# Graph attention: the pass over plain counts and the first head's masked pass, interleaved tile by tile

## The diff under test

TensorE's body of a product is put in a function, `product(it, u, t)`, unchanged but for one thing: the wait for the eviction of unit n - 2 stands ahead of a unit's first tile. The order of the calls is new. TensorE takes plain tiles 0 to 3 alone, then plain tile 4, masked tile 0, plain tile 5, masked tile 1, and so on; after plain tile 19 and masked tile 15 come masked tiles 16 to 19 of the first head, and then the second head's 20 tiles as before. Both halves of PSUM are then open at once. No other engine's code is changed.

```diff
+                def product(it, u, t):
+                    n = it * (GRP + 1) + u
+                    if n >= 2 and t == 0:
+                        pe.wait_ge(evicted, n - 1)
...
+                LEAD = 4
                 for it in range(IT):
-                    g = it // NB
-                    for u in range(GRP + 1):
-                        n = it * (GRP + 1) + u
-                        if n >= 2:
-                            pe.wait_ge(evicted, n - 1)
+                    for t in range(NT + LEAD):
+                        if t < NT:
+                            product(it, 0, t)
+                        if t >= LEAD:
+                            product(it, 1, t - LEAD)
+                    for u in range(2, GRP + 1):
                         for t in range(NT):
-                            if u == 0:
-                                k = it * NT + t
-                                pe.wait_ge(plain_a, k + 1)
...
+                            product(it, u, t)
```

More of the change, by code:

```diff
@@ L2335, in _ @@
             def _(pe):
-                for it in range(IT):
-                    g = it // NB
-                    for u in range(GRP + 1):
-                        n = it * (GRP + 1) + u
-                        if n >= 2:
-                            pe.wait_ge(evicted, n - 1)
-                        for t in range(NT):
-                            if u == 0:
-                                k = it * NT + t
-                                pe.wait_ge(plain_a, k + 1)
[L2346 to L2356, removed]
@@ new lines, in product @@
+                def product(it, u, t):
+                    n = it * (GRP + 1) + u
+                    if n >= 2 and t == 0:
+                        pe.wait_ge(evicted, n - 1)
+                    if u == 0:
+                        k = it * NT + t
+                        pe.wait_ge(plain_a, k + 1)
+                        side, done = plain[:, k % ARING, :], used_plain
+                        moving = X[it // NB][:, t, :, 2 * DA:4 * DA]
+                    else:
+                        k = it * GRP * NT + (u - 1) * NT + t
+                        pe.wait_ge(masked, k + 1)
+                        side, done = S[:, k % RING, :], used
+                        moving = X[it // NB][:, t, u - 1, :]
+                    for q in range(TB):
+                        mm = pe.matmul(ps[:, n % 2 * TB + q, 0:PW], side[:, q * P:(q + 1) * P], moving,
+                                       start=(t == 0), stop=(t == NT - 1))
+                    mm.then_inc(done, 1)
```

## What the kernel has to compute

```python
    x = h @ W                      # 2500 x 64
    el = x @ Wl.T                  # one number per node and head
    er = x @ Wr.T
    e = el[src] + er[dst]
    e = jnp.exp(jax.nn.leaky_relu(e, negative_slope=0.2))
    rowsum = jax.ops.segment_sum(e, src, num_segments=N)
    w = e / jnp.maximum(rowsum, EPS)[src]
    heads = [jax.ops.segment_sum(w[:, hd:hd + 1] * x[dst], src, num_segments=N) for hd in range(H)]
    out = jnp.stack(heads, axis=1)
    out = jax.nn.elu(out + b)
```

## The kernel as it stood

| | us |
|---|---|
| Median of 3 runs (2622.18 to 2624.77) | 2622.64 |
| The profiled execution's own time | 2628.58 |
| Its span | 2626.9 |
| The attention loop, first mask to end of the last | 1814.21 to 2177.18 |
| TensorE (PE) busy over the span | 1981.1 (75%) |
| VectorE (DVE) busy over the span | 1519.6 (58%) |
| ScalarE (ACT) busy over the span | 1120.7 (43%) |

### One profiled run, no edit

One profiled execution on the slowest core, in us unless ns is written; L12 is line 12 of the kernel. 1 busy time (PEld: TensorE's weight loads), 2 busy tenths in 40 slices (PEclk: granted clock), 3 DMA queues, 4 the chain that ended last, 5 costly groups with the idle time before them and its releaser, 6 DMA issues. The chain is left out here.

```text
span 2626.9 us, 39157 instructions
## 1 busy us (share of the span) xinstructions
PE 1981.1 (75%) x12688; PEld 1587.2 (60%) x12689; DVE 1519.6 (58%) x2752; ACT 1120.7 (43%) x2100; POOL 392.4 (15%) x339
## 2 busy tenths in 40 slices
PE   4888879747929538837796489745999995699997
PEld 2455545436905327733395489725888884488887
DVE  7987761344360356652245555367999995355554
ACT  0468860015330127721153367423443331377674
POOL 1000000012010016730000377422000000011010
PEclk9999989958959868978898599866999996699999
DMA  1235463000023025644200445321233220000001
GB/s 49 101 154 207 200 227 126 17 17 17 1 86 121 4 95 150 181 134 161 73 1 7 137 158 171 104 83 48 89 97 97 70 68 13 14 13 24 24 13 40
DMA packets 133360, 222.59 MB, mean 85 GB/s; under 512 B 17565, under 2 KB 98973, under 8 KB 133075
## 3 DMA queue, kind: packets, MB, share of 16 engines
q1 hardware_dynamic: 122119, 190.51, 21.3%
q0 software_dynamic: 11088, 30.03, 3.8%
HBM read 146.27 MB, written 74.24 MB: 84 GB/s over the span
## 5 line engine op out<-in xcount | busy, mean ns | idle before, releaser
L837 PE MATMUL g_ps<-g_at,g_y 128*128 128x512 f16 x1170 | 261.9, 386 | 123.9 <-DMA g_at<-counts_t_high 118.3
L1957 DVE TENSOR_TENSOR e_h_low<-x_feat,e_h_high 128x512 fp32r<-128x512 f32 (+1 forms) x240 | 169.6, 709 | 245.1 <-ACT e_h_high L1882 245.1
L2243 DVE SCALAR_TENSOR_TENSOR att_masked<-dinv_row,att_thr,x_feat 128x512 fp32r<-128x512 f32 x400 | 277.2, 747 | 31.8 <-PE att_ps L2354 23.6
L837 PEld LDWEIGHTS g_ps<-g_at,g_y 128*128 128x128 f16 x1170 | 115.7, 99 | 267.9 <-DMA g_at<-counts_t_high 119.6
L1881 ACT ACTIVATE x_feat<-e_hps,e_b 128x512 f32<-128x512 f32 (+1 forms) x240 | 177.9, 741 | 202.2 <-issue 99.7
L2354 PE MATMUL att_ps<-att_xl_parts,att_masked 128*128 128x260 f32 x1600 | 230.0, 294 | 25.7 <-DVE att_masked L2243 23.1
L2354 PEld LDWEIGHTS att_ps<-att_xl_parts,att_masked 128*128 128x128 f32 x1600 | 203.4, 189 | 51.3 <-DVE att_masked L2243 40.4
L478 DVE TENSOR_TENSOR hot_key<-o_tok,dinv_row x240 | 195.4, 814 | 0.0
L526 PE MATMUL count_ps<-hot_key,hot_lo 128*128 x960 | 177.1, 309 | 18.5 <-DVE hot_key L478 13.6
L1824 PE MATMUL e_yps<-e_w_high,e_h_high 128*128 128x256 f32 (+1 forms) x640 | 182.9, 286 | 2.2 <-DVE e_h_low L1957 2.2
L1824 PE MATMUL e_yps<-e_w_high,e_h_low 128*128 128x256 f32 (+1 forms) x640 | 181.6, 284 | 0.0
(11 more groups left out here) (472 smaller groups left out, 4698.7 us busy)
## 6 DMA issues: line engine op xcount, KB each, us to landing
g_at<-counts_t_high SPq DMA_DIRECT2D x12, 2560.0 KB
x_feat<-counts_high SPq DMA_DIRECT2D x40, 640.0 KB, 4.1
e_w_in<-in_L_ffn_W SPq DMA_DIRECT2D x35, 512.0 KB, 4.0
e_w_in<-in_L_ffn_expert_w SPq DMA_DIRECT2D x56, 256.0 KB, 3.5
counts_t_high<-turn_high SPq DMA_DIRECT2D x20, 640.0 KB, 4.6
counts_t_low<-turn_low SPq DMA_DIRECT2D x20, 640.0 KB, 5.9
counts_high<-count_row SPq DMA_DIRECT2D x20, 640.0 KB, 2.9
counts_low<-count_row SPq DMA_DIRECT2D x20, 640.0 KB, 4.1
```

The source lines that it names most:

```text
L837: pe.matmul(ps[:, k, :], y2[:, part, s, k * P:(k + 1) * P], at[:, b % 2, :, s, :], start=(s == 0 and part == 0), stop=False, skip_group_ch ...
L1957: dve.tensor_tensor(h_parts[i][1][:, v % 2, f, 0:w], h_sb[i][:, f, 0:w], h_parts[i][0][:, v % 2, f, 0:w].bitcast(F32), ALU.subtract).then_ ...
L2243: dve.scalar_tensor_tensor(S[:, n % RING, :], EL[:, it % 2, u - 1, :], thr[:, t, h:h + 1], A[:, t, :], ALU.is_gt, ALU.mult).then_inc(maske ...
```

## On the chip

Faster: a run takes 0.89% less time than it did.

| us | before | changed |
|---|---|---|
| Median | 2623.14 (4 runs) | 2599.53 (4 runs, 2598.30 to 2602.75) |
| Ratio | | 0.9911, 95% interval 0.9894 to 0.9928 |
| Profiled execution | 2628.58 | 2598.30 |
| Loop, first mask to end of the last | 362.97 | 340.0 (1808.00 to 2148.01) |

The prediction was 2601 us, with 2597 to 2609 as its range. The medians differ by 23.6 us. The two profiled executions differ by 30.3, of which 23.0 lie in the loop. Another 6.2 us lie ahead of it (the first mask starts at 1808.00, against 1814.21), in phases whose code is the same in both.

What follows compares the result with a forecast made beforehand. VectorE bounds the loop, but for 2.07 us an iteration of waiting on TensorE's order. Gains 2.7 + 18.6 + 1.0 = 22.3 us take the median 2622.64 to 2600.3, or 2601.3 without the slow stretch: forecast 2601, range 2597 to 2609.

Steps and rivals of the forecast that it cites:

- The ring wait: Iterations 1 to 9: VectorE's wait at mask 13 on a full ring goes, 2.07 us each, 18.6 us in all.
- Iteration 0: First iteration, without `finish`: the ring still fills, but VectorE waits 2.1 us in place of 4.83, gain 2.7 us.
- The slow stretch: Around 1990.60, clock granted at 0.60: a late TensorE uses its slack, gain 1.0 us, perhaps nothing in other executions.
- The added wait: First masked product now waits for the previous iteration's eviction right behind plain tile 4; just in time, taken as nothing.
- Alternating: TensorE switching between plain and masked products: costs nothing (29.0 us an iteration), at most 31.6 us, hidden under VectorE's 34.66.
- Rival A: TensorE is the bound, by its summed weight loads, and the time stays 2622.6 us; chance 4%.
- Rival B: Each of 31 changes between rings an iteration costs TensorE a 0.2 us wake: gain 11 us, 2611.6 us; chance 6%.
- Rival C: TensorE's clock falls in the loop and the kernel gets slower, 2636 us with half of a period slow; chance 3%.
- TensorE was to wait for masks more than before: Sign named for the loop: TensorE's waits for VectorE's masks grow, all in the second head; no size given.

Runs made afterwards that it cites:

- The short rings: The ring of masks cut from 13 slots to 8, in the order of before (2672.1 us) and in the changed order (2606.2 us).
- the changed kernel once more: The changed kernel timed again, unaltered, beside the kernel before on one chip: median 2600.84 us, ratio 0.9908.
- the one with 20 products added: Changed kernel with the second head's first product done twenty times more an iteration: 2645.8 us.
- lead 0: Changed kernel with no plain tiles taken by TensorE ahead of the first alternating pair, in place of four: 2601.4 us.
- lead 12: Changed kernel with twelve plain tiles taken by TensorE ahead of the first alternating pair, in place of four: 2599.6 us.
- the one with 10 products added: Changed kernel with the second head's first product done ten times more, 40 added matmuls an iteration: 2605.2 us.
- the ring of 8: Changed kernel with 8 slots in the ring of masks in place of 13: 2606.2 us.

## Review

### Why the prediction was right

The mechanism was right: VectorE was the bound but for a wait on a full ring, and the new order takes that wait away. The sum was 22.3 us, and the loop gave 23.0, of which some 0.6 are a difference of TensorE's clock between the two profiled executions and not the change's (iteration 0 below). By its steps:

- *The ring wait, 9 x 2.07.* The period was to be 34.66 us and is 34.655. Eight periods give 16.6 us, the ninth the same. The short rings show that it was the ring, the leads that only m0's place matters.
- *Iteration 0, 4.83 to 2.1, gain 2.7.* The one term that was off: VectorE waited 1.1 us, in five short waits and not one long one, and lost its overlap five times, 1.5 in all, a gain of 3.3. m15 was to be done 20.5 us after the first mask's start, and was at 19.9 (1828.08 less the wake of 0.2). The step that gave too much was the first six products: 5.4 us in the trace of before, 4.7 here (p0's load starts 0.58 us behind the first mask, p5's 5.28), as the clock reached its full rate sooner. Windows of the changed kernel (columns as Rows 1):

```profile
1807.00:1811.00 4.00, 2.42 (x11) 2.43 (x12) 3.00 (x5) 2.94 (x6) 0.56 (x1) 0.50 0.00 0
1811.00:1813.00 2.00, 2.00 (x12) 2.00 (x12) 2.00 (x4) 1.54 (x3) 0.00 (x0) 0.57 0.00 0
1813.00:1827.00 14.00, 14.00 (x118) 14.00 (x117) 13.25 (x20) 7.74 (x13) 0.00 (x0) 1.00 0.05 10
...
1973.00:1976.00 3.00, 3.00 (x15) 3.00 (x15) 3.00 (x6) 0.00 (x0) 0.00 (x0) 0.52 0.50 162
```

  The 0.57 of the second row puts the rise at 1812.7, 4.7 us after the first mask; by the 0.52 of the earlier trace rows it was at about 1820.2 before, 6.0 us after. The new order doesn't explain it: the changed kernel once more had its rise after 4.5 us and the one with 20 products added after 4.6, but lead 0, lead 12, both rings of 8 and the one with 10 products added after 6.0 to 6.1. The kernel before with the early rise would have had m0 done, and its loop over, some 0.6 us sooner as well (an estimate from its product starts), so like for like the gain is 22.4 us. Lead 0's 0.6 us over the changed kernel, and 0.6 of the 2.0 and 3.8 us of lead 12 and the ring of 8, may be the clock's too.
- *The slow stretch, 1.0.* Its like came again, in the last row above: from 1973 to 1976 the clock was granted at 0.52, half of its full rate, behind a stretch in which TensorE waited for masks. It cost nothing, as the eight periods around it are even. That is the prediction's "a late TensorE eats its 5.7 us of slack", seen. Whether the executions that were not profiled had such a stretch is not known.
- *The added wait, nothing.* m0 started 2.49 us behind the border, p5 at 3.01, 0.1 later than reckoned. Without any cover (lead 0) TensorE loses 2.6 us an iteration and the loop at most 0.6 in all.
- *Alternating, nothing.* 0.483 us a product, the lower of the two bounds.
- *Rival A*, TensorE as the bound by the sum of its weight loads, falls, by the 23 us gained and by the 40 added matmuls an iteration that cost nothing in the steady part. The Trainium skill's rule, in "Perfetto Trace Analysis", section "Identifying the Most-Contended Engine", ranks the engines the wrong way round here, 124% against 93%; the section names the share of peak arithmetic beside the weight loads, which the prediction left out and which isn't worked out here. *Rival B*, a wake at each change of ring (31 in an iteration, and one more at its border, which the prediction doesn't count), falls with 0.483. *Rival C*, the clock, had its slow stretch and no second one in the steady part, and the slack took it.

One sign that the prediction gave came out the other way: TensorE was to wait for masks more than before. Its waits do all lie in the second head now, but its weight loads waited 32.6 us in 49 waits, where it was 40.4 in 72: some 3.9 us an iteration in place of 4.5. The prediction's own numbers say so: TensorE's 29.0 us of work stay, and the period shrinks from 36.73 to 34.66, so less of it is idle. The argument against rival C has it right, that the stretch in which TensorE waits gets shorter.

VectorE's own work is what ties the two kernels together: 362.97 us less ten waits (23.6 and ten overlaps of 0.085) is 338.5; 340.0 less 1.1 and five overlaps is 338.5.

### What to carry to other kernels

Where two engines each wait for the other within one period, look for the stretch in which the consumer works on something that the producer doesn't feed; if a ring fills there, reorder the consumer's work so that the ring is drained from early on. The drained ring then needs fewer slots: five less cost 3.8 us and not 45. Whether more slots with the old order would have done the same was not run. Before trusting such a gain, compute each engine's work in a period from starts, not from busy time: the greater of the two is where it ends, and the difference says what delays are free.

### What I had not expected of the hardware

- GpSimd and VectorE, both reading two operands from SBUF, met in two ways. In one they shared, GpSimd's operations of 128 x 520 taking 1.27 to 1.55 us and 26 masks 22.83. In the other VectorE lost nothing (17.32) and GpSimd's first operation lasted 12.98 us, until VectorE's row of masks was over. Each held for four iterations of one execution, and the iteration ahead of them had 8.59 us of the second and then the first.
- The clock's rise at the start of the loop came 1.3 us sooner in one execution than in the other (4.7 against 6.0 us after the first mask), though TensorE's work ahead of it was the same, and its idle stretch too (30 us); it moved iteration 0's wait by 0.6 us.
